# A two-layer attention kernel: attention matmuls grouped into four double slots an iteration, with other PSUM banks, opening and rings

### What does this kernel compute?

```python
# layer 0 (x: 32 x 256 x 256, time_emb: 32 x 256)
nx = _ada_rmsnorm(x, time_emb, ...)            # scale and shift from a small network
q, k, v = nx @ wq + bq, nx @ wk + bk, nx @ wv + bv
q, k = rope(q), rope(k)
probs = softmax(q k^T / sqrt(16))
x = x + (probs v) @ wo + bo
nx = _ada_rmsnorm(x, time_emb, ...)
x = x + (gelu(nx @ w_gate) * (nx @ w_up)) @ w_down
# layer 1 (hidden = x, w = time_emb)
h = _sln(hidden, w, ...)                       # layer norm, gain and shift from w
q, k, v = split(h @ Wqkv.T + bqkv)
att = softmax(q k^T) / sqrt(256)
h1 = (att v) @ Wp.T + bp + hidden
out = _sln(h1, w, ...) + h1
```

### Which lines change?

Slots are joined two and two: `attend_two` runs the attention matmuls of slot sl, its weighted sum, and the attention matmuls of slot sl + 1, and the full-size work of both slots follows. The lists of VectorE, ScalarE, GpSimd and the DMA queue are put in the order that goes with it, and the `d_banks` are dealt anew. In the opening, job 0's scores alternate between `s_pair` and `t_pair`, job 2's projections are made during them, and two low parts of weights move from GpSimd to VectorE. Layer 1's weights are loaded late, in three pieces, in place of the early load of all. In the last job the transposed scores alternate between the two pairs. Layer 1's bias row is added once before the store to `mid` in place of after each load, and layer 1's gain rows and outputs get two buffers each.

```diff
+            def attend_two(i, sl):
+                attend(i, sl)
+                weigh(i, sl)
+                attend(i, sl + 1)
             def long_step(i):
-                for sl in range(SLOTS):
-                    attend(i, sl)
-                    weigh(i, sl)
-                    if sl == 0:
-                        if on(i - 1):
-                            max_turn(i - 1, 1)
-                        if on(i):
-                            project_v(i)
-                        if on(i - 4, 0):
-                            ffn_out(i - 4, 0, 1)
...
+                attend_two(i, 0)
+                if on(i - 4, 0):
+                    ffn_out(i - 4, 0, 1)
+                max_turn(i - 1, 1)
+                project_v(i)
+                if on(i - 4, 0):
+                    ffn_out(i - 4, 1, 0)
+                    ffn_out(i - 4, 1, 1)
+                o_turn(i - 2)
+                attend_two(i, 2)
+                project_qk(i + 1, 0)
...
@@ scores(j, sl), job 0 alone
+                banks = s_bank
+                if j == 0 and sl % 2 == 1:
+                    banks = t_bank
+                    if sl > 1:
+                        pe.wait_ge(n.maxed, sl - 1)
...
@@ scores_t(j, sl), the last job alone
+                if j == JOBS - 1 and sl % 2 == 1:
+                    banks = s_bank
+                if j == JOBS - 1 and sl > 0:
+                    wait(pe, n.maxed, j, SLOTS, SLOTS)
+                    wait(pe, n.exped, j, SLOTS, sl - 1)
...
@@ VectorE, short_step
+                if on(i):
+                    maxima(i, 0)
+                if on(i + 1) and i > SHORT:
+                    norm_lowA(i + 1)
...
+                if on(i):
+                    maxima(i, 1)
+                if on(i - 3) and i > SHORT:
+                    add_res(i - 3)
...
+                if on(i):
+                    maxima(i, 2)
+                if on(i + 1):
+                    qk1_lower(i + 1, 0)
+                if on(i):
+                    maxima(i, 3)
+                if on(i - 2):
+                    norm_o(i - 2)
...
@@ TensorE, the scores of job 0
+                if sl == 4:
+                    project_qk(2, 0)
+                if sl == 6:
+                    project_qk(2, 1)
+                if sl == 7:
+                    project_v(2)
+                    turnA(3)
...
@@ VectorE (was GpSimd)
+            def low_weights(c):
+                dve.wait_ge(staged[c], 16)
+                dve.wait_ge(split_h[c], 1)
+                V.tensor_tensor(wl[c][:, :], stage[c], wh[c][:, :].bitcast(F32), ALU.subtract).then_inc(split_l[c], 1)
...
-        gs, x_out = qk_sw[:, 0], qk_sw[:, 1]
+        gs_ring, out_ring = (qk_sw[:, 0], gated[:, 0]), (qk_sw[:, 1], gated[:, 1])
...
```

More of the change, by code:

```diff
@@ L306, in bias_row @@
                 for k in range(KT):
-                    mm(o, bvb[layer][:, k, :], weights[:, k * 1024 + 768:(k + 1) * 1024], start=k == 0, stop=False)
+                    mm(o, bvb[layer][:, k, :], weights[k], start=k == 0, stop=False)
                 mm(o, ones[0:1, 0:P], bo_row[0:1, layer, :], start=False, stop=True).then_inc(row_made, 1)
@@ L316, in scores @@
                     wait(pe, n.stack1, j, 96, 96)
-                wait(pe, n.maxed, j, SLOTS, sl)
+                banks = s_bank
[3 more added lines that the diff above has]
+                        pe.wait_ge(n.maxed, sl - 1)
+                elif j == 0:
+                    if sl > 0:
+                        pe.wait_ge(n.maxed, sl - 1)
+                else:
+                    wait(pe, n.maxed, j, SLOTS, sl)
                 for q in range(TT):
@@ L320, in scores @@
                         p0 = 64 * par
-                        last = mm(s_bank[par][:, q * S:(q + 1) * S], stack[p0:p0 + ROWS, r, sl, 0, q * P:(q + 1) * P],
+                        last = mm(banks[par][:, q * S:(q + 1) * S], stack[p0:p0 + ROWS, r, sl, 0, q * P:(q + 1) * P],
                                   stack[p0:p0 + ROWS, r, sl, 1, :], start=True, stop=True)
@@ L330, in scores_t @@
                     wait(pe, n.rows1, j, 32, 32)
-                wait(pe, n.exped, j, SLOTS, sl)
+                banks = t_bank
+                if j == JOBS - 1 and sl % 2 == 1:
[3 more added lines that the diff above has]
+                    wait(pe, n.exped, j, SLOTS, sl - 1)
+                else:
+                    wait(pe, n.exped, j, SLOTS, sl)
                 for k in range(TT):
@@ L334, in scores_t @@
                         p0 = 64 * par
-                        last = mm(t_bank[par][:, k * S:(k + 1) * S], stack[p0:p0 + ROWS + 1, r, sl, 1, k * P:(k + 1) * P],
+                        last = mm(banks[par][:, k * S:(k + 1) * S], stack[p0:p0 + ROWS + 1, r, sl, 1, k * P:(k + 1) * P],
                                   stack[p0:p0 + ROWS + 1, r, sl, 0, :], start=True, stop=True)
@@ new lines, in long_step @@
+                turn_attn(i - 2)
+                if on(i - 3, 0):
+                    up(i - 3, 0)
+                attend_two(i, 4)
+                if on(i - 3, 0):
+                    gate(i - 3, 2)
+                max_turn(i, 0)
+                if on(i - 3, 0):
+                    gate(i - 3, 3)
+                project_out(i - 2)
+                if on(i - 3, 0):
+                    up(i - 3, 1)
+                attend_two(i, 6)
+                if on(i - 3, 0):
+                    up(i - 3, 2)
+                    up(i - 3, 3)
@@ L515, in early_step @@
+                if on(i - 2, 0):
+                    turnB(i - 2)
+                project_qk(i + 1, 1)
+                if on(i - 3, 0):
+                    ffn_out(i - 3, 0, 0)
+                turnA(i + 2)
             def early_step(i):
@@ L520, in early_step @@
                         max_turn(i - 1, 1)
-                        project_qk(i + 1, 0)
-                    if sl == 1 and on(i - 2):
-                        o_turn(i - 2)
+                    if sl == 1:
+                        if on(i - 2):
+                            o_turn(i - 2)
+                        if i == 1:
+                            project_qk(i + 2, 0)
                     if sl == 3:
@@ L531, in early_step @@
                             project_out(i - 2)
[L532 to L536, removed]
+                    if sl == 7 and on(i - 2):
+                        turnB(i - 2)
                         turnA(i + 2)
             def short_step(i):
[L540 to L570, removed]
@@ new lines, in short_step @@
+                attend_two(i, 0)
+                if i == SHORT:
+                    ffn_out(i - 4, 0, 1)
+                    project_v(i)
+                if on(i - 1):
+                    max_turn(i - 1, 1)
+                if i == SHORT:
+                    ffn_out(i - 4, 1, 0)
+                    ffn_out(i - 4, 1, 1)
+                if on(i + 1):
+                    project_qk(i + 1, 0)
+                attend_two(i, 2)
+                if on(i - 2):
+                    o_turn(i - 2)
@@ L572, in _ @@
+                if on(i + 1):
+                    project_qk(i + 1, 1)
+                attend_two(i, 4)
+                if on(i):
+                    max_turn(i, 0)
+                if on(i - 2):
+                    turn_attn(i - 2)
+                if on(i + 1):
+                    project_v(i + 1)
+                attend_two(i, 6)
+                if on(i + 2):
+                    turnA(i + 2)
+                if on(i - 2):
+                    project_out(i - 2)
             pe.wait_ge(consts, 3)
@@ L588, in _ @@
             pe.wait_ge(presets, 5)
-            bias_row(0, stage[0])
+            bias_row(0, [stage[0][:, k * 1024 + 768:(k + 1) * 1024] for k in range(KT)])
             pe.wait_ge(rest_in, 16)
@@ L600, in _ @@
             project_v(1)
-            pe.wait_ge(w1_in, 16)
+            pe.wait_ge(w1_in[3], 16)
             pe.wait_ge(mods, 1)
-            bias_row(1, w1)
+            bias_row(1, [w1_out[:, k, :] for k in range(KT)])
+            pe.wait_ge(mods1, 2)
             for sl in range(SLOTS):
@@ L792, in add_res @@
                 wait(dve, n.out_made, j, 1, 1)
-                wait(dve, n.res_rowed, j, 1, 1)
+                if on(j, 0):
+                    wait(dve, n.res_rowed, j, 1, 1)
+                else:
+                    wait(dve, n.res_loaded, j, 16, 16)
                 wait(dve, n.scaledB, j - MIDS, 2, 2)
@@ L825, in add_ffn @@
                 if tt == 0:
-                    wait(dve, n.stored, j - 1, 16, 16)
+                    wait(dve, n.mid_rowed, j - 1, 1, 1)
                     wait(dve, n.scaledN, j - 1, 2, 2)
@@ new lines, in second_step, with third_step @@
+                        times_cos(3, 1)
+            def third_step():
+                for sl in range(SLOTS):
+                    if sl == 6:
+                        moments(0, 1, n.msB, True)
+                    if sl == 2:
+                        norm_o(0)
+                    maxima(2, sl)
+                    if sl == 1:
+                        sumsA(4)
```

(306 more changed lines are left out.)

503 lines of the change are left out of this document (124 added, 379 removed).

### What did one profiled run look like?

How to read it: one execution, slowest core, us unless ns; L and a number is a source line. 1 busy time by engine, 2 the same in 40 slices (tenths; PEclk the granted TensorE clock), 3 DMA queues, 4 the chain that set the end, 5 groups by cost and what they waited for, 6 DMA issues and landing times. The chain is left out here.

```text
span 1879.4 us, 45159 instructions
## 1 busy us (share of the span) xinstructions
PE 1797.0 (96%) x17232; PEld 1464.0 (78%) x17232; DVE 1406.2 (75%) x2450; ACT 1323.8 (70%) x2128; POOL 458.6 (24%) x392
## 2 busy tenths in 40 slices
PE   7689999999999999999999999999999999999994
PEld 6468888888888888888888888888777777777763
DVE  5667777777777777777777767666888888888884
ACT  3457777767777776777677677766777778877773
POOL 1412222222222222222222222000222222222223
PEclk8689999999999999999999999999999999999997
DMA  6644454444445344534444454345777777777761
GB/s 184 131 83 83 88 91 80 85 94 89 85 83 99 79 89 89 91 84 85 92 85 91 86 91 88 72 80 86 138 146 139 147 146 145 151 136 152 134 129 51
DMA packets 148885, 196.31 MB, mean 104 GB/s; under 512 B 21505, under 2 KB 89633, under 8 KB 148162
## 3 DMA queue, kind: packets, MB, share of 16 engines
q1 hardware_dynamic: 146466, 191.08, 52.9%
q10 hardware_dynamic: 2208, 2.36, 0.8%
HBM read 49.60 MB, written 25.23 MB: 40 GB/s over the span
## 5 line engine op out<-in xcount | busy, mean ns | idle before, releaser
L689 DVE TENSOR_REDUCE mx<-s_pair 128x4 f32<-128x1024 f32 x512 | 625.4, 1222 | 216.6 <-PE s_pair L321 211.4
L1114 ACT ACTIVATE probs<-t_pair 128x1024 f32<-128x1024 f32 x512 | 524.9, 1025 | 260.6 <-PE t_pair L335 254.1
L276 PE MATMUL d_banks<-nbh,wh 128*128 128x256 f32 x1024 | 299.3, 292 | 0.7 <-DVE qk_hl L818 0.7
L321 PE MATMUL s_pair<-stack 48*128 48x256 f32 x2048 | 262.6, 336 | 30.0 <-DVE mx L689 22.3
L277 PE MATMUL d_banks<-nbh,wl 128*128 128x256 f32 x1024 | 288.3, 281 | 0.0
L278 PE MATMUL d_banks<-nbl,wh 128*128 128x256 f32 x1024 | 287.3, 281 | 0.0
L346 PE MATMUL o_bank<-probs,val 128*17 128x256 f32 x4096 | 274.9, 387 | 0.0
L321 PEld LDWEIGHTS s_pair<-stack 48*128 48x128 f32 x2048 | 156.0, 189 | 111.7 <-DVE mx L689 35.8
L276 PEld LDWEIGHTS d_banks<-nbh,wh 128*128 128x128 f32 x1024 | 192.9, 188 | 32.9 <-issue 28.7
L335 PE MATMUL t_pair<-stack 49*128 49x256 f32 x2048 | 206.7, 280 | 6.2 <-ACT probs L1114 5.9
L277 PEld LDWEIGHTS d_banks<-nbh,wl 128*128 128x128 f32 x1024 | 193.0, 188 | 0.0
(11 more groups left out here) (127 smaller groups left out, 3743.2 us busy)
## 6 DMA issues: line engine op xcount, KB each, us to landing
stack<-qk_hl SPq DMA_DIRECT2D x750, 128.0 KB, 4.7
qk_sw<-qk SPq DMA_DIRECT2D x256, 64.0 KB, 2.0
x_in<-in_x SPq DMA_DIRECT2D x32, 256.0 KB, 3.3
x_res<-in_x SPq DMA_DIRECT2D x32, 256.0 KB, 2.6
mid<-x_ffn SPq DMA_DIRECT2D x32, 256.0 KB, 4.9
mid_n<-x_nrm SPq DMA_DIRECT2D x32, 256.0 KB, 3.2
x_in<-mid_n SPq DMA_DIRECT2D x32, 256.0 KB, 6.1
x_res<-mid SPq DMA_DIRECT2D x32, 256.0 KB, 5.3
```

What stands on the lines that cost most here:

```text
L276: mm(o, ah, bh, start=start and k == 0, stop=False, skip_group_check=True)
L321: last = mm(s_bank[par][:, q * S:(q + 1) * S], stack[p0:p0 + ROWS, r, sl, 0, q * P:(q + 1) * P], stack[p0:p0 + ROWS, r, sl, 1, :], start=T ...
L689: V.tensor_reduce(mx[:, half, :, s::HALF].rearrange("p q c -> p c q"), s_pair[:, :, :].rearrange("p c (q k) -> p c q k", q=TT), AX_X, ALU. ...
L1114: A(probs[:, g % 2, :, h:h + 2, :].rearrange("p k j q -> p j k q"), t_pair[:, :, :].rearrange("p c (k q) -> p c k q", k=TT), ACT.Exp, scal ...
```

### How fast was the old version?

| what | value |
|---|---|
| median of three runs | 1882.67 us |
| the profiled execution | 1881.16 us, span 1879.4 us |
| PE (TensorE matmul) busy | 1797.0 us, 96% |
| DVE (VectorE) busy | 1406.2 us, 75% |
| ACT (ScalarE) busy | 1323.8 us, 70% |
| POOL (GpSimd) busy | 458.6 us, 24% |
| `maxima`, the reduction of `s_pair` | 512 of 1222 ns |
| `exps`, the exponentials of `t_pair` | 512 of 1025 ns |

### What did the forecast say?

The prediction took TensorE to set the time in the steady part, and waits between engines to decide the opening and end. Its terms summed as 1883 + 3 - 15 - 7 = 1864 us, range 1840 to 1892 us.

### What happened to the run time?

The edit cost 0.72% of the run time.

The changed kernel takes 1899.26 us in the median of six runs (1895.21 to 1905.38), the kernel before 1886.49 us in six; the ratio is 1.0072, with a 95% interval of 1.0045 to 1.0098. It is slower by 0.7%, where 1% faster was forecast. The profiled executions lie a little further apart, 18.5 us: spans of 1897.9 and 1879.4 us.

The account below looks back on a forecast made before the run.

Parts of the forecast that it names:

- +3 us in the steady part: Iterations between opening and end: step saving against the new wait, put between near zero and +13 us, taken as +3 us.
- -15 in the opening: Opening: alternating banks, early projections, low parts off GpSimd and later weights fill TensorE's idle holes, 15 us back.
- -7 at the end: End: two pairs for the last exponentials and two buffers for gain rows and outputs shorten last waits, about 7 us.
- The saving of a double slot: TensorE, steady part: joining two slots saves a step each way between full-size and attention matmuls, 0.15 us a double slot.
- The wait: Double slots, steady part: second scores wait about 0.2 us for VectorE's reduction of the first, taking the saving back.
- the balance: Steady part, 252 double slots: -0.15 + 0.2 us each gives +13 us, near zero if reductions start at 0.55 us.
- the strong way to a slower kernel: VectorE late to each double slot's first reduction; second scores wait 0.2 us longer in all 252, +50 us, about 1914 us.

### Why was the prediction wrong?

The forecast was 1864 us, 1% faster, in three terms: +3 us in the steady part, -15 in the opening, -7 at the end. The measured time is 1899.26 us against 1886.49, 12.8 us slower. Stage by stage only the two profiled runs can be compared, and they lie 18.5 us apart: +33 us in the iterations (+31.1 in the 32 long ones, +1.9 in the short ones), -1.8 us in the opening, -0.3 us between long and short ones and -12.4 us at the end.

In what follows a double slot is the pair of slots that the change joins; its second scores wait until VectorE's reduction has emptied the one buffer of the first. A bank is one of the three PSUM buffers of the full-size work.

**The main cause** is the pairing of slots in the long iterations. With these alone put back to single slots, with the banks and the lists of TensorE, VectorE and ScalarE that belong to them, and all else as changed, the kernel took 1870.8 us, 28.4 us less than the changed kernel and 0.8% less than the kernel before.

**The saving of a double slot was about right in size.** The prediction took 0.15 us for the steps between full-size and attention matmuls that pairing saves. A long iteration became 0.97 us longer (37.51 against 36.54 us) while it got waits of 1.27 us for reductions and 0.36 us for banks, both derived below; so pairing gave some 0.66 us, or 0.17 a double slot. This is a remainder and so an estimate, and the way to it was not as forecast. By the starts in the traces one step is saved and not one each way: behind the weighted sum the next operation starts 0.31 us after the start of the last matmul, be it full-size work as before or scores that need not wait. What goes is one step into the scores, 0.21 us where 0.12 takes its place, so 0.09 us a double slot; the rest lies in the places of the turns (transposes), whose last matmul was followed by full-size work after 0.15 us for one kind of turn and is now after 0.03. The Trainium skill, TensorEngine Tiling (Array Packing), Key Properties, says that a change of the tiling mode drains TensorE. The traces show a price where full-size matmuls of 128 rows and scores of 48 rows meet, 0.21 us from start to start in place of 0.12; whether that is a drain no run here shows.

**The wait was right in kind and too small: this is the step that failed.** The prediction said that the second scores wait about 0.2 us for the reduction of the first, 0.8 us an iteration, and rounded the balance down to +3 us. Without the wait, in the run with first reductions over half of the keys, scores follow scores after 1.655 us. In the changed kernel the means over iterations 5 to 34 are 1.896, 1.845, 2.326 and 1.827 us for the four double slots: 1.27 us above four times 1.655. Three of the four wait 0.17 to 0.24 us, as foreseen. The third waits 0.67 us, because VectorE takes its list in order and a product that waits for a transfer stands in it ahead of the reduction. Before the change such lateness was free in the long iterations, as full-size work lay between any two scores: the reduction of the seventh started 2.24 us after them in the mean, and from 200 to 1200 us no scores waited for one. The prediction had late reductions only as the strong way to a slower kernel, 0.2 us in all 252 double slots. They came instead in one double slot of the long iterations: there the second scores follow after 2.12 to 2.16 us in 19 of 32, 0.3 us more than with a punctual reduction (1.83 us), after 2.9 to 3.3 us in seven and after 2.4 us in two; the last four long iterations, which have no such product, take 1.89 us, and the short ones 1.83 to 1.90 us. By these figures the term was 0.47 us an iteration too small, an estimate of 15 us in all.

**A wait was left out.** In a double slot the full-size work comes in one stretch, and TensorE runs into banks that ScalarE and VectorE have not emptied. In the changed kernel, from 200 to 1200 us, or 26.7 long iterations, it waited 6.5 us for the gated halves and 3.0 us for the residual of the feed-forward part, 0.36 us an iteration, some 11 us in all; before, such waits came to 0.2 us in all 1000. These are the waits of TensorE after (total us, times, longest us):

```profile
PE s_pair L345 <- DVE mx L719: 22.5, 54, 1.6
PE d_banks L291 <- ACT gated L1247: 6.5, 26, 0.3
PE d_banks L291 <- DVE x_ffn L861: 3.0, 7, 0.6
```

ScalarE's list has table loads of 1.28 us there, ahead of the exponentials and of the gate function; the kernel before has as many, 128 in these two places. The Trainium skill, ScalarE: Activation LUTs, What ACT_TABLE_LOAD costs, gives about 1283 ns for one, and the trace agrees. No run took the loads away, so what part of the bank wait is theirs stays open.

**The waits are coupled.** With the product moved behind the reduction, that double slot took 1.895 us and no longer 2.326, and the kernel became slower, 1908.6 us: the rope sum, the high parts and the copy of the maxima came later, and TensorE waited for the bank of that copy, 13.7 us from 200 to 1200 us. With the first reductions halved the kernel gained 31.8 us, but of the 0.97 us that a long iteration had lost only 0.50 came back (37.02 us): the bank waits grew from 9.5 to 20.1 us between 200 and 1200 us. With the second reductions halved, the same work off VectorE, the gain was 4.1 us and not clear of noise; in the kernel before the first halving gave 7.7 us. So it is the reduction in the path that costs, not VectorE's load.

**In the short iterations the balance was near zero, as forecast**: 18.68 us against 18.61. With first reductions halved it was 18.22 us, and 18.52 us in the kernel before with the same halving: pairing gives 0.30 us there once its wait is short.

**The opening was sized three to eight times too large.** The prediction took 15 us from TensorE's idle time of 18.8 us between 50 and 100 us. Job 3 started 1.8 us sooner in the profiled run, and 2.9 to 4.9 us sooner in four more with the same opening. The iteration behind it then took 35.0 us in place of 31.9, and 33.6 us with single slots. Idle time is no gain when the chain that fills it is not followed: from the start to 125 us the waits of scores for maxima fell from 14.0 to 12.3 us, but the wait of the maxima's own turn rose from 1.3 to 5.4 us, and one of 5.85 us for exponentials behind a copy of weights came in. That copy moved back did not help either (1900.8 us): shorter waits for exponentials took its place, 7.1 us in all against 8.6, so the opening has further bounds, which stay open. The granted clock was much as before from 50 to 100 us, 0.74 of full speed against 0.71, and lower from 100 to 150 us, 0.81 against 0.86.

**The end was undersized, in the right direction**: 12.4 us in place of 7, and from the last reduction to the end of the span 33.3 us in place of 43.9. Its parts were not run apart.

### What carries over to other kernels?

Work that stands between two uses of a one-buffer resource is not free to move away: it hides the consumer's latency, and also its lateness. Before two such uses are put side by side, take from a timeline the full round (producer, consumer at its latest, release) and not the round with a punctual consumer, and look at what stands ahead of the consumer in its list. A change with several parts can hold a gain and a loss; here the double slots of the long iterations were worth +1.5% and all the rest -0.8%.

### What did the runs show of the hardware?

Times that were not expected: a reduction of 128 x 1024 took 1.22 us and of 128 x 512 0.69 us, so halving it shortened a round from 1.83 us to 1.65 only, where TensorE's own work set the limit. A weighted sum of 16 narrow matmuls kept the next operation back 0.31 us from its last start, whether scores or full-size work came next. And a stall of 5.85 us in the opening could go with no change in the time that can be seen, as shorter ones came in its place.
